# Splitting all four chunks of a cross layer into three fast matmuls, with a bank taken from the second layer's ring

## The chip, the cores and the metric

The kernel runs on one core of one Trainium2 chip. The metric is the time of one execution on the device in microseconds (us), median of the runs; less is better. The engines are named as the profile names them: PE (TensorE, matmuls; PEld are its weight loads), ACT (ScalarE), DVE (VectorE), POOL (GpSimd) and SP (which issues most DMAs).

## The reference, cut to what matters

1024 samples have 32 fields; each field is looked up in its own table and gives a row of 32 numbers (d). Two cross layers follow, for every sample and every d, and then a small tower:

```python
x0 = prev = e                                  # (1024, 32 fields, 32 d)
for W in (filter_0, filter_1):                 # (32*32, 128), (32*128, 128)
    z = einsum('bhd,bmd->bhmd', x0, prev).reshape(b, h * m, d)
    cur = relu(einsum('bpd,pn->bnd', z, W[0]))
    prev = cur; outs.append(cur)
z = sum(concatenate(outs, axis=1), axis=-1)    # (1024, 256)
h = relu(concatenate([z, dense_ctx], 1) @ W_top1 + b_top1)   # 272 -> 512
h = relu(h @ W_top2 + b_top2)                                # 512 -> 256
y = h @ W_top3                                               # 256 -> 1
```

## The kernel before, in words

The work is cut into 64 tiles `t`: 8 blocks of 128 samples, and in each block 8 tiles of four d (`T = 64`, `TPB = 8`). A tile has 512 columns (4 d times 128 samples).

**Layer 2** of a tile is 16 *pairs* `at` = 0 to 15, written by hand in this order on every engine. In a pair PE does group A (three 512-column matmuls into one bank of the ring `a_bank`) and group D (three into `d_bank`); each ring has 3 banks (`BANKS = 3`). The three matmuls of a group, L827 to L829, are one fp32 product split in two parts: high by high, high by low, low by high, all in the fast fp32r format. ACT multiplies A by a scalar per sample, four instructions of 128 columns (L432, `scaled`), which frees the A bank. DVE multiplies D by another scalar and adds `scaled`, four instructions (L691, `mixed`), which frees the D bank. POOL adds up the `mixed` pieces (L337) over a ring of 8 slots, ends a tile with two larger sums into `a_part`, and issues the indirect gathers (L333), four in each of the first 52 tiles or so. DVE adds the relu of `a_part` to `sum2` (L663).

**Layer 1** of tile t+1 is made between the pairs of tile t. Its input products are symmetric, so 1024 rows become four *chunks* of 128 products and one piece of 32 squares. DVE multiplies the base `x_bank` with a shifted copy (`products`, L610). Two chunks (`SPLIT = (0, 3)`) are split: ACT rounds the product to the high part (`z_hi`, L412), DVE subtracts (`z_lo`, L616), PE does three fast matmuls (L813 to L815). The other two (`PLAIN = (1, 2)`) are plain fp32 matmuls (L809; the trace records each as two). The squares are made for every tile by two ACT instructions and one DVE instruction (L419, L422, L623) into `z_stack`, which PE uses in one matmul (L818). All of it accumulates in `l1_bank`. ACT and DVE then make `p_hi` (L397) and `p_lo` (L629), without which PE cannot start tile t+1, and DVE adds the relu to `sum1` (L639). The eight PSUM banks are 3 + 3 + `l1_bank` + `x_bank`.

The places of these steps are a table of pair numbers near the top, for example `L1_AT` (after which pair PE does which chunk), `Z_AT`, `HI3_AT`, `LO3_AT`, `P_AT`. The queues run in the order written and wait on semaphores. The rule that ties PE to ACT is `wait(pe, a_scaled, n + 1 - BANKS)`: group A number n needs group n - 3 to be read out. Once per block, tile 5 of 8 turns the gathered rows of the next block (transposes on PE, `turn_out` on ACT, L381), tile 6 copies the scalars (`keep_scalars`, L391), and DVE folds the sums of the block before (L647, L670 and others). The tower runs after tile 63 on two banks.

Of the kernel before, what the change touches and what calls it, by code (L numbers as in the profile page):

```python
# [22 lines left out]
F32 = mybir.dt.float32  # L23
F32R = mybir.dt.float32r
I32 = mybir.dt.int32
ALU = mybir.AluOpType
# [14 lines left out]
BANKS = 3  # L41
# [17 lines left out]
SQUARES = 2  # L59

SPLIT_HIGH_AT = ((3, 6), (0, 1, 2, 3, 4, 5, 6, 7))
SPLIT_LOW_AT, SPLIT_LOW_NEEDS = ((5, 8), (5, 8, 9)), (1, 2, 7, 8, 10)
FEATURES2_AT = 10
# [5 lines left out]
def build_cin_tower(nc, dense_t, ids, tables, w0_pairs, w0_swapped, w0_last, w1, wt1, bt1, wt2, bt2, wt3, out):  # L69
    ctx = ExitStack()  # L70
    with ctx:
# [10 lines left out]
        w0 = sb("w0", [P, len(PLAIN), N])  # L82
        w0h = sb("w0h", [P, len(SPLIT), N], F32R)
        w0l = sb("w0l", [P, len(SPLIT), N], F32R)
# [7 lines left out]
        z = sb("z", [P, len(PLAIN), C])  # L92
        z_hi = sb("z_hi", [P, len(SPLIT), C], F32R)
        z_lo = sb("z_lo", [P, len(SPLIT), C], F32R)
        rolled_base = sb("rolled_base", [P, 2, C])
# [22 lines left out]
        feat1h = sb("feat1h", [P, B], F32R)  # L118
        feat1l = sb("feat1l", [P, B], F32R)
        feat2h = sb("feat2h", [P, B], F32R)  # L120
        feat2l = sb("feat2l", [P, B], F32R)
# [6 lines left out]
        w0b = mixed_flat[:, CHUNKS * N:2 * CHUNKS * N]  # L128
        w0c = mixed_flat[0:F, 2 * CHUNKS * N:2 * CHUNKS * N + N]
# [54 lines left out]
        x_rows_out = sem("x_rows_out")  # L184
        loaded = [sem("loaded0"), sem("loaded1")]
# [22 lines left out]
        stack_ready = sem("stack_ready")  # L208
        l1_done = sem("l1_done")
# [29 lines left out]
        def bank_no(t, at):  # L239
            return (group_no(t, at) + FIRST_BANK) % BANKS  # L240
# [20 lines left out]
        def _(sp):  # L261
# [36 lines left out]
            for t in range(2, T):  # L298
                if t % TPB == 0:
                    write_x_rows(t // TPB)  # L300
                load(t)

            sp.wait_ge(d_added, PAIRS * (T - TPB))
            sp.wait_ge(e_ready, len(KEEP_AT) * BT)
            sp.wait_ge(turned, 2 * BT)
            sp.wait_ge(x_rows_out, 128 * BT)
            sp.dma_start(wt1_sb[:, :, :], wt1[0:2 * P, :].rearrange("(k p) n -> p k n", p=P)).then_inc(tower_in, 16)
            sp.dma_start(wt1_dense[:, :], wt1[2 * P:2 * P + DENSE, :]).then_inc(tower_in, 16)
            sp.dma_start(wt2_sb[:, :, :], wt2.rearrange("(k p) n -> p k n", p=P)).then_inc(tower_in, 16)

            sp.wait_ge(stack_ready, T - 1)
# [52 lines left out]
        def _(act):  # L364
            act.wait_ge(w0_summed, 1)
            for i, k in enumerate(SPLIT):
                nc.scalar.activation(w0h[:, i, :], w0_whole[:, k * N:(k + 1) * N], ACT.Copy)
# [31 lines left out]
            def base(t):  # L399

                act.wait_ge(loaded[t % 2], loads_of(t))
                act.wait_ge(stack_ready, t)
                if (t - 2) % TPB == TURN_TILE and (t - 2) // TPB + 1 < BT:
                    act.wait_ge(turned_out, 2 * ((t - 2) // TPB + 2))
                nc.scalar.activation(x_bank[:, :], xb[:, t % 2, 0, :], ACT.Copy).then_inc(base_in_psum, 1)

            def high_part(t, k):
# [15 lines left out]

            def tile(t):
                act.wait_ge(e_ready, kept(t))
                for at in range(PAIRS):
# [3 lines left out]
                    for h in range(HG):  # L430
                        field = j * F + 2 * HG * g + h
                        last = nc.scalar.activation(scaled[:, at % (2 * HALF), h * N:(h + 1) * N],  # L432
                                                    a_bank[bank_no(t, at)][:, h, :], ACT.Copy,
# [4 lines left out]
                    if t // TPB + 1 < BT:  # L438
                        b = t // TPB + 1
                        if t % TPB == TURN_TILE and at == TURN_AT[0] + 1:  # L440
                            turn_out(b, 0, l1_bank[:, :])
                        if t % TPB == TURN_TILE and at == TURN_AT[1] + 1:
                            turn_out(b, 1, x_bank[:, :])
                        if t % TPB == TURN_TILE + 1 and at in KEEP_AT:
                            keep_scalars(b, KEEP_AT.index(at))
                    if t + 1 < T:
                        if at == HI3_AT:
                            high_part(t + 1, 3)
                        if at in SQUARE_AT:
                            square(t + 1, SQUARE_AT.index(at))  # L450
                        if at == P_AT:
                            layer1_out(t + 1)
                    if t + 2 < T:
                        if at == BASE_AT:
                            base(t + 2)
                        if at == HI0_AT:
                            high_part(t + 2, 0)
# [513 lines left out]
```

## Time and profile before

| what | value |
|---|---|
| time, median of 3 runs | 1720.62 us (1718.74 to 1721.94) |
| the profiled execution: its time, its span | 1721.52 us, 1719.5 us |
| PE busy | 1663.9 us, 97% |
| DVE busy | 1546.8 us, 90% |
| POOL busy | 1496.5 us, 87% |
| ACT busy | 1407.3 us, 82% |
| granted TensorE clock | full (9 or more tenths) in all 40 slices |

The span is the time from the first instruction to the last. A busy share says how much of it an engine was working, not whether anything waited for it. A matmul's recorded length includes the way through the array, so back-to-back matmuls overlap in the record; the distance between two starts is the cost of one.

### The profile page before, as it was taken

How to read it: one execution, taken by the hardware profiler on the slowest of the kernel's cores; microseconds unless marked ns; L12 is line 12 of the kernel's file. 1: busy time of each engine (PE TensorE's matmuls, PEld its weight loads, DVE VectorE, ACT ScalarE, POOL GpSimd, SP SyncE). 2: the span in 40 equal slices, each digit the busy share in tenths (PEclk: the TensorE clock that was granted, in tenths of full speed). 3: DMA queues.
4: the chain of work that ended last, by engine and by line, in shares of the span. 5: the costliest groups of instructions: out<-in, count | busy, mean ns of one | idle time of the engine just before them, and what ended most of it. 6: DMA issues, size and time to landing. Idle time of an engine off the chain costs nothing.

```text
span 1719.5 us, 28370 instructions
## 1 busy us (share of the span) xinstructions
PE 1663.9 (97%) x7072; PEld 1315.5 (77%) x7072; DVE 1546.8 (90%) x4820; ACT 1407.3 (82%) x4605; POOL 1496.5 (87%) x1158
## 2 busy tenths in 40 slices
PE   0999999999999999999999999999999999999998
PEld 0777877877877877787777787787787778778775
DVE  2799989999999999999999999999999999999894
ACT  4788888888878888888888888888888888888894
POOL 7799998999989989999989999999998997787782
PEclk9999999999999999999999999999999999999999
DMA  3311221212211121111221122121211112111100
GB/s 76 80 48 58 55 74 53 65 49 67 65 51 48 65 74 48 60 62 37 83 65 47 52 61 74 47 64 58 64 60 58 49 55 80 45 49 62 58 1 1
DMA packets 66945, 97.52 MB, mean 57 GB/s; under 512 B 8602, under 2 KB 25530, under 8 KB 66779
## 3 DMA queue, kind: packets, MB, share of 16 engines
q1 hardware_dynamic: 58586, 91.49, 15.3%
q0 software_dynamic: 8192, 4.21, 2.9%
q8 instruction: 56, 0.92, 0.2%
q14 instruction: 111, 0.90, 0.1%
HBM read 89.38 MB, written 6.30 MB: 56 GB/s over the span
## 4 chain that ended last, share of the span: by engine, by line
PE 95%; POOL 2%; ACT 2%; issue 1%; DVE 0%; DMA 0%; DVEq 0%; ACTq 0%
PE d_bank L827 14%; PE a_bank L827 13%; PE a_bank L828 13%; PE a_bank L829 13%; PE d_bank L829 13%; PE d_bank L828 13%; PE l_bank L809 6%; POOL landing L333 2%; PE l_bank L813 2%; PE l_bank L814 2%; PE l_bank L815 2%; PE l_bank L818 1%; ACT scaled L432 1%; PE a_bank L921 1%; PE a_bank L910 0%
## 5 line engine op out<-in xcount | busy, mean ns | idle before, releaser
L432 ACT ACTIVATE scaled<-a_bank,e_ring 128x128 f32<-128x128 f32 x4096 | 1168.5, 380 | 242.2 <-PE a_bank L829 235.2
L691 DVE SCALAR_TENSOR_TENSOR mixed<-d_bank,e_ring,scaled 128x128 f32<-128x128 f32 x4096 | 1128.6, 346 | 108.8 <-ACT scaled L432 106.0
L337 POOL TENSOR_TENSOR pair<-mixed 128x512 f32<-128x512 f32 x512 | 660.3, 1304 | 121.6 <-DVE mixed L691 106.8
L827 PE MATMUL a_bank<-w1h,p_hi 128*128 128x512 f32 x1024 | 452.2, 442 | 0.0
L827 PE MATMUL d_bank<-w1h,p_hi 128*128 128x512 f32 x1024 | 402.3, 393 | 4.2 <-DVE mixed L691 4.2
L828 PE MATMUL a_bank<-w1l,p_hi 128*128 128x512 f32 x1024 | 399.8, 390 | 0.0
L829 PE MATMUL a_bank<-w1h,p_lo 128*128 128x512 f32 x1024 | 399.7, 390 | 0.0
L829 PE MATMUL d_bank<-w1h,p_lo 128*128 128x512 f32 x1024 | 399.2, 390 | 0.0
L828 PE MATMUL d_bank<-w1l,p_hi 128*128 128x512 f32 x1024 | 398.9, 390 | 0.0
L337 POOL TENSOR_TENSOR a_sum<-pair 128x512 f32<-128x512 f32 x256 | 343.3, 1341 | 20.1
L333 POOL DMA_INDIRECT landing<-in_tbl,ids_all x256 | 254.4, 994 | 46.8 <-issue 14.9
L828 PEld LDWEIGHTS a_bank<-w1l,p_hi 128*128 128x128 f32 x1024 | 192.6, 188 | 65.2 <-issue 30.3
L827 PEld LDWEIGHTS a_bank<-w1h,p_hi 128*128 128x128 f32 x1024 | 192.4, 188 | 64.9 <-issue 30.4
L827 PEld LDWEIGHTS d_bank<-w1h,p_hi 128*128 128x128 f32 x1024 | 192.2, 188 | 58.2 <-DVE mixed L691 18.1
L829 PEld LDWEIGHTS a_bank<-w1h,p_lo 128*128 128x128 f32 x1024 | 192.1, 188 | 41.8
L829 PEld LDWEIGHTS d_bank<-w1h,p_lo 128*128 128x128 f32 x1024 | 192.2, 188 | 40.3
L828 PEld LDWEIGHTS d_bank<-w1l,p_hi 128*128 128x128 f32 x1024 | 192.2, 188 | 39.5
L337 POOL TENSOR_TENSOR a_sum<-a_sum 128x1024 f32<-128x1024 f32 x64 | 154.8, 2418 | 1.9
L809 PE MATMUL l_bank<-z,w 128*128 128x512 f32 x256 | 130.7, 592 | 0.7 <-issue 0.7
L337 POOL TENSOR_TENSOR a_part<-a_sum 128x512 f32<-128x512 f32 x64 | 83.1, 1298 | 5.0
L610 DVE TENSOR_TENSOR z<-x_bank,xb 128x512 f32<-128x512 f32 x124 | 85.1, 687 | 0.0
L663 DVE SCALAR_TENSOR_TENSOR sum<-a_part,sum 128x512 f32<-128x512 f32 x56 | 65.9, 1177 | 0.0
(135 smaller groups left out, 1092.7 us busy)
## 6 DMA issues: line engine op xcount, KB each, us to landing
xb<-x_rows SPq DMA_DIRECT2D x310, 256.0 KB
landing<-in_tbl,ids_all POOLq DMA_INDIRECT x256, 3.1
x_rows<-x_t SPq DMA_DIRECT2D x32, 128.0 KB
x_rows<-x_t SPq DMA_DIRECT2D x32, 64.0 KB
landing<-in_wt SPq DMA_DIRECT2D x1, 512.0 KB, 6.4
e_ring<-in_wt SPq DMA_DIRECT2D x1, 512.0 KB, 11.3
mixed<-in_w_pairs SPq DMA_DIRECT2D x1, 256.0 KB, 3.3
mixed<-in_w_swapped SPq DMA_DIRECT2D x1, 256.0 KB, 2.9
```

The costliest lines, as they stand in the source:

```text
L333: nc.gpsimd.indirect_dma_start(landing[b % 2][:, f, :], None, tables[f], bass.IndirectOffsetOnAxis(ap=ids_all[:, b, f:f + 1], axis=0)).the ...
L337: nc.gpsimd.tensor_tensor(out_, in0, in1, ALU.add).then_inc(pool_summed, 1)
L432: last = nc.scalar.activation(scaled[:, at % (2 * HALF), h * N:(h + 1) * N], a_bank[bank_no(t, at)][:, h, :], ACT.Copy, scale=e_ring[:, t ...
L610: nc.vector.tensor_tensor(to, one, other, ALU.mult).then_inc(z_ready, 1)
L663: nc.vector.scalar_tensor_tensor(out=sum2[:, :], in0=new, scalar=0.0, in1=sum2[:, :], op0=ALU.max, op1=ALU.add).then_inc(combined, 1)
L691: last = nc.vector.scalar_tensor_tensor(out=mixed[:, slot, cols], in0=d_bank[bank_no(t, at)][:, h, :], scalar=e_ring[:, t % (2 * TPB), fie ...
L809: nc.tensor.matmul(l1_bank[:, :], w0[:, i, :], z[:, i, :], start=first, stop=False)
L813: nc.tensor.matmul(l1_bank[:, :], w0h[:, i, :], z_hi[:, i, :], start=first, stop=False)
L814: nc.tensor.matmul(l1_bank[:, :], w0l[:, i, :], z_hi[:, i, :], start=False, stop=False)
L827: nc.tensor.matmul(o, p_hi[:, par, cols], hi, start=True, stop=False)
L828: nc.tensor.matmul(o, p_hi[:, par, cols], lo, start=False, stop=False)
L829: return nc.tensor.matmul(o, p_lo[:, par, cols], hi, start=False, stop=True)
```

## The change

All four chunks are now split (`z_hi`, `z_lo`, three fast matmuls each). The products of chunks 0 to 2 go through a PSUM bank of their own, `z_bank`, those of chunk 3 still through `x_bank`. The bank comes from layer 2: the A ring has two banks, the D ring keeps three. The squares are made once for four tiles (128 rows at once, in `l1_bank` as scratch) and carried to `z_stack` by three small DMAs per tile on SP's queue. ACT makes the relu of layer 2 from `a_part` into `z_bank`, and DVE adds it from there. The preparation of the tower's weights is spread over tiles 58 to 63, and the tower uses four banks.

```diff
-BANKS = 3
+A_BANKS, D_BANKS = 2, 3
-SPLIT = (0, 3)
-PLAIN = (1, 2)
-L1_AT = {6: 0, 7: 1, 8: 2, 9: 3, 10: 4}
+Z0_AT, HI0_AT, LO0_AT = 14, 0, 0
+Z_AT, HI_AT, LO_AT = (1, 4, 7), (3, 6, 9), (3, 6, 9)
+L1_AT = {3: (0,), 5: (1,), 8: (2,), 11: (3, 4)}
+P_AT, P_LO_AT, SUM1_AT, BASE_AT, SUM2_AT = 12, 12, 13, 13, 10
+SQUARES_TILE, SQUARES_AT = FOUR - 2, 15
+FOLD1_AT, FOLD2_AT = (2, 5), (2, 5)
+TURN_TILE, TURN_AT, TURN_OUT_AT = TPB - 3, (0, 11), (1, 12)
...
+        def product_place(t, k):
+            if t == 0:
+                return spread_bank[0][k]
+            if t == 1:
+                return xb[:, 1, k + 1, :]
+            return x_bank[:, :] if k == CHUNKS - 1 else z_bank[:, :]
...
+            def square_four(n, t):
+                act.wait_ge(four_in, 16 * (n + 1))
+                act.wait_ge(sum1_added, t + 1 if t == 0 else t + 2)
+                nc.scalar.activation(l1_bank[:, :], x_four[:, :], ACT.Square).then_inc(four_squared, 1)
...
+                nc.scalar.activation(sq_hi[:, :], x_four[:, :], ACT.Square).then_inc(four_squared, 1)
...
+            def relu_layer2(t):
+                act.wait_ge(pool_summed, pool_steps(t, POOL_OPS))
+                act.wait_ge(z_lo_ready, CHUNKS * (t + 3) - 1 if t + 2 < T else CHUNKS * T)
+                nc.scalar.activation(z_bank[:, :], a_part[:, t % 2, :, :].rearrange(flat), ACT.Relu).then_inc(relued, 1)
...
+            def stack(t):
+                par, rows = t % 2, slice(F * (t % FOUR), F * (t % FOUR + 1))
+                sp.wait_ge(four_split, t // FOUR + 1)
+                wait(sp, l1_done, t - 1)
+                for q, part in enumerate((sq_hi, sq_lo, sq_hi)):
+                    sp.dma_start(z_stack[F * q:F * (q + 1), par, :].bitcast(F32),
+                                 part[rows, :].bitcast(F32)).then_inc(stacked[par], 16)
...
-                    wait(pe, a_scaled, n + 1 - BANKS)
+                    wait(pe, a_scaled, n + 1 - A_BANKS)
...
-            pe.wait_ge(a_scaled, PAIRS * T)
+            pe.wait_ge(combined, T - 1)
```

PE's queue, layer 1 of the next tile, before: the end of group D of pair 7 with the second chunk behind it, and pair 8.

```order
L829 MATMUL d_bank<-w1h,p_lo 128x512
L809 MATMUL l_bank<-z,w 128x512
L827 MATMUL a_bank<-w1h,p_hi 128x512
L828 MATMUL a_bank<-w1l,p_hi 128x512
L829 MATMUL a_bank<-w1h,p_lo 128x512
```

The same queue after the change, at pair 11, where the last chunk and the squares stand.

```order
L904 MATMUL d_bank<-w1h,p_lo 128x512
L885 MATMUL l_bank<-z_hi,w0h 128x512
L886 MATMUL l_bank<-z_hi,w0l 128x512
L887 MATMUL l_bank<-z_lo,w0h 128x512
L893 MATMUL l_bank<-z_stack,w_stack 128x512
L902 MATMUL a_bank<-w1h,p_hi 128x512
```

One plain matmul per plain chunk has become three fast ones, and the squares' matmul follows the fourth chunk at once.

ACT's queue before, from the copy of the base (after pair 13) to `p_hi` of the next tile (after pair 11); x8 are two pairs.

```order
L405 ACTIVATE x_bank<-xb 128x512
L432 ACTIVATE scaled<-a_bank,e_ring 128x128 x8
L412 ACTIVATE z_hi<-l_bank 128x512
L432 ACTIVATE scaled<-a_bank,e_ring 128x128 x24
L412 ACTIVATE z_hi<-x_bank 128x512
L432 ACTIVATE scaled<-a_bank,e_ring 128x128 x8
L419 ACTIVATE x_bank<-xb 32x512
L432 ACTIVATE scaled<-a_bank,e_ring 128x128 x4
L422 ACTIVATE z_stack<-xb 96x512
L432 ACTIVATE scaled<-a_bank,e_ring 128x128 x12
L397 ACTIVATE p_hi<-l_bank 128x512
```

The same stretch after the change, at a tile with squares (one in four; the others lack the L474 and L478 rows), up to the third `z_hi`.

```order
L462 ACTIVATE x_bank<-xb 128x512
L502 ACTIVATE scaled<-a_bank,e_ring 128x128 x8
L474 ACTIVATE l_bank<-x_four 128x512
L478 ACTIVATE sq_hi<-x_four 128x512
L502 ACTIVATE scaled<-a_bank,e_ring 128x128 x4
L468 ACTIVATE z_hi<-z_bank 128x512
L502 ACTIVATE scaled<-a_bank,e_ring 128x128 x12
L468 ACTIVATE z_hi<-z_bank 128x512
L502 ACTIVATE scaled<-a_bank,e_ring 128x128 x12
L468 ACTIVATE z_hi<-z_bank 128x512
```

A `z_hi` now stands after pairs 0, 3, 6 and 9, and every fourth tile has two squares back to back between pair 15 and pair 0.

DVE's queue after the change, from the first product (after pair 14) to the last `z_lo` (after pair 9) of a tile without squares.

```order
L675 TENSOR_TENSOR z_bank<-x_bank,xb 128x512
L764 SCALAR_TENSOR_TENSOR mixed<-d_bank,e_ring,scaled 128x128 x8
L680 TENSOR_TENSOR z_lo<-z_bank,z_hi 128x512
L764 SCALAR_TENSOR_TENSOR mixed<-d_bank,e_ring,scaled 128x128 x4
L675 TENSOR_TENSOR z_bank<-x_bank,xb 128x512
L764 SCALAR_TENSOR_TENSOR mixed<-d_bank,e_ring,scaled 128x128 x8
L680 TENSOR_TENSOR z_lo<-z_bank,z_hi 128x512
L764 SCALAR_TENSOR_TENSOR mixed<-d_bank,e_ring,scaled 128x128 x4
L675 TENSOR_TENSOR z_bank<-x_bank,xb 128x512
```

Product and `z_lo` alternate over the one bank: each product waits in the queue until the `z_lo` before it has left `z_bank`. Before, products stood after pairs 13, 0, 2 and 3 and only two `z_lo` followed, after pairs 15 and 5.

## Rows read from the trace of the kernel before

**Rows 1.** The page: busy time and share of each engine, instructions

```profile
PE 1663.9 (97%) x7072; PEld 1315.5 (77%) x7072; DVE 1546.8 (90%) x4820; ACT 1407.3 (82%) x4605; POOL 1496.5 (87%) x1158
```

**Rows 2.** The page: the chain that ended last, by engine

```profile
PE 95%; POOL 2%; ACT 2%; issue 1%; DVE 0%; DMA 0%; DVEq 0%; ACTq 0%
```

**Rows 3.** The waits: engine and line, releaser, us, times, longest

```profile
ACT scaled L432 <- PE a_bank L829: 235.2, 518, 2.2
```

**Rows 4.** PE's timeline, squares' matmul, once per tile: start, length, what

```profile
862.27 0.40 PE L818 MATMUL l_bank<-z_stack,w_stack 96*128 96x512 f32 x1
887.42 0.40 PE L818 MATMUL l_bank<-z_stack,w_stack 96*128 96x512 f32 x1
914.28 0.40 PE L818 MATMUL l_bank<-z_stack,w_stack 96*128 96x512 f32 x1
```

**Rows 5.** PE's timeline: group A of pair 0 and of pair 2, one tile

```profile
844.18 0.39 PE L827 MATMUL a_bank<-w1h,p_hi 128*128 128x512 f32 x1
846.90 0.39 PE L827 MATMUL a_bank<-w1h,p_hi 128*128 128x512 f32 x1
```

**Rows 6.** ACT's timeline: start, length, what [idle before it <-releaser]

```profile
847.78 1.15 ACT L432 ACTIVATE scaled<-a_bank,e_ring 128x128 f32<-128x128 f32 x4 [0.22 <-PE a_bank L829]
...
857.50 1.15 ACT L432 ACTIVATE scaled<-a_bank,e_ring 128x128 f32<-128x128 f32 x4 [0.48 <-PE a_bank L829]
...
867.83 2.16 ACT L432 ACTIVATE scaled<-a_bank,e_ring 128x128 f32<-128x128 f32 x8
869.86 0.62 ACT L412 ACTIVATE z_hi<-l_bank 128x512 fp32r<-128x512 f32 x1
870.34 2.37 ACT L432 ACTIVATE scaled<-a_bank,e_ring 128x128 f32<-128x128 f32 x8
```

**Rows 7.** DVE's timeline: one wait for ACT, and a `z_lo` between two pairs

```profile
858.78 1.13 DVE L691 SCALAR_TENSOR_TENSOR mixed<-d_bank,e_ring,scaled 128x128 f32<-128x128 f32 x4 [0.96 <-ACT scaled L432]
...
897.72 1.11 DVE L691 SCALAR_TENSOR_TENSOR mixed<-d_bank,e_ring,scaled 128x128 f32<-128x128 f32 x4
898.76 0.68 DVE L616 TENSOR_TENSOR z_lo<-l_bank,z_hi 128x512 fp32r<-128x512 f32 x1
899.36 1.11 DVE L691 SCALAR_TENSOR_TENSOR mixed<-d_bank,e_ring,scaled 128x128 f32<-128x128 f32 x4
```

**Rows 8.** PE's timeline: the D group released by the last of these

```profile
900.52 0.50 PE L827 MATMUL d_bank<-w1h,p_hi 128*128 128x512 f32 x1
900.86 0.39 PE L828 MATMUL d_bank<-w1l,p_hi 128*128 128x512 f32 x1
```

**Rows 9.** POOL's timeline: first adds of two tiles, the only long wait between

```profile
854.36 2.53 POOL L337 TENSOR_TENSOR pair<-mixed 128x512 f32<-128x512 f32 x2
...
871.79 1.29 POOL L337 TENSOR_TENSOR pair<-mixed 128x512 f32<-128x512 f32 x1 [0.44 <-DVE mixed L691]
...
879.50 2.52 POOL L337 TENSOR_TENSOR pair<-mixed 128x512 f32<-128x512 f32 x2
```

**Rows 10.** DVE's groups, forms apart: count, busy us, mean ns, idle

```profile
L663 DVE SCALAR_TENSOR_TENSOR sum<-a_part,sum 128x512 f32<-128x512 f32 x56 | 65.9, 1177 | 0.0
L639 DVE SCALAR_TENSOR_TENSOR sum<-l_bank,sum 128x512 f32<-128x512 f32 x64 | 43.6, 681 | 0.0
L670 DVE TENSOR_TENSOR fold<-sum 128x256 f32<-128x256 f32 x8 | 7.6, 949 | 0.0
```

**Rows 11.** The page's DMA issues: the slowest landing of 512 KB, us

```profile
e_ring<-in_wt SPq DMA_DIRECT2D x1, 512.0 KB, 11.3
```

**Rows 12.** PE's timeline: first matmul of tile 0 and of tile 63

```profile
56.64 0.48 PE L827 MATMUL a_bank<-w1h,p_hi 128*128 128x512 f32 x1
...
1655.81 0.39 PE L827 MATMUL a_bank<-w1h,p_hi 128*128 128x512 f32 x1
```

**Rows 13.** PE's timeline: a wait in tile 63, and the tower's first matmul

```profile
1676.28 0.50 PE L827 MATMUL d_bank<-w1h,p_hi 128*128 128x512 f32 x1 [1.75 <-DVE mixed L691]
...
1684.13 0.50 PE L907 MATMUL a_bank<-z_stack,wd_stack 96*128 96x512 f32 x1 [0.55 <-ACT scaled L432]
```

More of the change, by code:

```diff
@@ L91, in build_cin_tower @@
         xb = sb("xb", [P, 2, CHUNKS + 1, C])
[L92 to L95, printed above, removed]
+        x_four = sb("x_four", [FOUR * F, C])
+        sq_hi = sb("sq_hi", [FOUR * F, C], F32R)
+        sq_lo = sb("sq_lo", [FOUR * F, C], F32R)
+        z_hi = sb("z_hi", [P, CHUNKS, C], F32R)
+        z_lo = sb("z_lo", [P, CHUNKS, C], F32R)
         z_stack = sb("z_stack", [3 * F, 2, C], F32R)
@@ L365, in _ @@
             act.wait_ge(w0_summed, 1)
-            for i, k in enumerate(SPLIT):
-                nc.scalar.activation(w0h[:, i, :], w0_whole[:, k * N:(k + 1) * N], ACT.Copy)
+            nc.scalar.activation(w0h[:, :, :].rearrange(flat), w0_whole, ACT.Copy)
             for q in range(2):
@@ L437, in tile @@
                         keep_scalars(0, KEEP_AT.index(at))
[L438 to L445, printed above, removed]
+                    if turns_in(t) and at == TURN_OUT_AT[0]:
+                        turn_out(t // TPB + 1, 0, l1_bank[:, :])
@@ L446, in tile @@
+                    if turns_in(t) and at == TURN_OUT_AT[1]:
+                        turn_out(t // TPB + 1, 1, x_bank[:, :])
+                    if t // TPB + 1 < BT and t % TPB == TURN_TILE + 1 and at in KEEP_AT:
+                        keep_scalars(t // TPB + 1, KEEP_AT.index(at))
                     if t + 1 < T:
[L447 to L450, printed above, removed]
+                        if at == HI0_AT and t > 0:
+                            high_part(t + 1, 0)
+                        if at in HI_AT:
+                            high_part(t + 1, HI_AT.index(at) + 1)
@@ L461, in tile @@
+                    if t + 2 < T and at == BASE_AT:
+                        base(t + 2)
+                    if squares_in(t) is not None and at == (1 if t == 0 else SQUARES_AT):
+                        square_four(squares_in(t), t)
+                    for k in SPLIT_HIGH_AT.get((t, at), ()):
+                        split_high(k)
+                    if t + 1 == T and at == FEATURES2_AT - 2:
                         features2_high(0)
@@ L594, in products @@
                     dve.wait_ge(spread, t * (CHUNKS + 1) + k + 2)
-                    one, other = spread_bank[k], xb[:, t, 0, :]
+                    one, other = spread_bank[t][k], xb[:, t, 0, :]
                 else:
@@ L610, in products @@
-                nc.vector.tensor_tensor(to, one, other, ALU.mult).then_inc(z_ready, 1)
+                    if k == CHUNKS - 1:
+                        dve.wait_ge(z_ready, CHUNKS * t + k)
+                    else:
+                        dve.wait_ge(z_lo_ready, CHUNKS * t + k if k else CHUNKS * (t - 1) + CHUNKS - 1)
+                        if k == 0:
+                            wait(dve, combined, t - 2)
+                nc.vector.tensor_tensor(product_place(t, k), one, other, ALU.mult).then_inc(z_ready, 1)
@@ L655, in sum_layer2 @@
             def sum_layer2(t):
-                dve.wait_ge(pool_summed, pool_steps(t, POOL_OPS))
-                new = a_part[:, t % 2, :, :].rearrange(flat)
+                if t + 1 < T:
+                    dve.wait_ge(relued, t + 1)
+                    new = z_bank[:, :]
+                else:
+                    dve.wait_ge(pool_summed, pool_steps(t, POOL_OPS))
+                    new = a_part[:, t % 2, :, :].rearrange(flat)
                 if t % TPB == 0:
@@ L759, in _ @@
                 products(0, k)
-            for k in SPLIT:
+            for k in range(CHUNKS):
                 low_product(0, k)
-            stack_low(0)
+            stack_low_first()
             low_part(0)
@@ L858, in tile @@
                         turn_features(0)
[L859 removed]
+                    if turns_in(t):
                         b = t // TPB + 1
```

317 lines of the change are left out of this document (167 added, 150 removed).

## The prediction

> **What bounds the kernel now.** I read the page first: PE is busy 97% of the span, DVE 90%, POOL 87%, ACT 82% [rows 1]. Busy shares alone don't say who waits, so the chain that ended last comes second: 95% of it is PE [rows 2]. The waits say the same from the other side: ACT stands idle 235.2 us, always for group A of PE [rows 3]. Third, the timeline. The squares' matmul comes once per tile, and from 862.27 to 887.42 is 25.15 us [rows 4]. Groups A of pair 0 and pair 2 start 2.72 us apart, twelve fast matmuls without a gap: 0.2267 us each, a pair 1.36 us [rows 5]. A tile has 96 + 6 + 1 = 103 fast matmuls, 23.35 us; the 1.80 us left are the two plain chunks, so a plain chunk costs 0.90 us. Nothing else is in a regular tile: PE never waits in it. The exception shows at 914.28: a tile of 26.86 us, 1.71 us over, when DVE folds [rows 4]; four blocks have such a tile.
>
> **What the change takes from PE.** A plain chunk of 0.90 us becomes 3 x 0.2267 = 0.68 us, twice per tile. A tile is then 109 fast matmuls, 24.71 us instead of 25.15: over the 63 intervals between tile starts **-27.7 us**. The rest of the work is what the shorter cover costs.
> The Trainium skill, "FP8 and Floating Point Precision", section TensorE Precision Notes, gives true fp32 four passes through the array. By it a plain chunk would be 4 x 0.2267 = 0.907 us and the saving 28.6 us; the trace nearly agrees, and its 27.7 stands.
>
> **How late may ACT be, with two A banks?** Let s(k) be the start of group A of pair k. ACT starts on it 0.88 us later (846.90 to 847.78), takes 1.15 us [rows 5, 6]; DVE's end at 899.36 + 1.11 = 900.47 let PE run as if from 900.86 - 0.2267 = 900.63, so a release costs 0.16 us [rows 7, 8], and I take the same for ACT. Group A of pair k+2 stands 2.72 us behind, so ACT may be 2.72 - 0.88 - 1.15 - 0.16 = 0.53 us late; with three banks it was 1.89. ACT's pair costs 1.015 us (867.83 to 869.86, two pairs), an operation put between costs 0.48 [rows 6]; I take 0.5. A pair with one adds 0.15 us of lateness, a pair without takes 0.34 away, and each layer-1 chunk of PE takes 0.68 more. A single operation therefore costs nothing: `z_hi` after 0, 3, 6, 9, the relu after 10 (with `z_hi` at 9: 0.3), `p_hi` at 12 and the base at 13 (0.3) stay under 0.53. Two places don't:
> - Squares, one tile in four, 15 times: two operations after pair 15, 1.015 + 1.0 - 1.36 = 0.66 late, then `z_hi` behind pair 0, 0.81. PE loses 0.81 - 0.53 = 0.28 us.
> - Turned rows, seven times: `turn_out` now stands beside `p_hi` at 12 and the base follows at 13. The same sum, 0.28 us, **+2.0 us**.
>
> **How late may DVE be?** DVE can start a pair when ACT's `scaled` is there: 857.50 + 1.15 to 858.78 is 0.13 us, so at s(k) + 2.16 [rows 6, 7]. A pair costs 1.04, an operation between 0.60 (897.72, 898.76, 899.36) [rows 7]: a pair with one adds 0.28 of lateness, without one it takes 0.32 off. D keeps three banks and may be about 1.3 late, so no D group waits. What is close is the split: `z_lo` of chunks 1, 2, 3 is made after pairs 3, 6, 9, and PE wants it after pairs 5, 8, 11. A punctual DVE has it there at 2.16 + 1.04 + 0.68 + 0.16 = 4.04 us after s(k), and PE comes at 3 x 1.36 = 4.08 (chunks 2, 3) or, with chunk 0 between, 4.76 (chunk 1). Lateness is zero after pair 11 (PE does 0.91 us of layer 1 there); operations at 12, 13, 14 make 0.84, pair 15 takes it to 0.52, `z_lo` and product at 0 and 1 raise it to 1.08, and pair 3 sees 0.76. So chunk 1 is 0.76 + 4.04 - 4.76 = 0.04 us late, chunks 2 and 3 are punctual (after pairs 5 and 8 a chunk's 0.68 us clears the lateness). **+2.5 us** over 63 tiles. With `z_lo` of the squares at 15, DVE is 0.60 later, less PE's own 0.28: 0.32 more at chunk 1. Squares in all 0.60 us, 15 times, **+9.0 us**.
> - Folds: they move to pairs 2 and 5. The first is 949 ns [rows 10] and falls right ahead of chunk 1, with nothing to cover it: about 0.87 us; the other layer's fold, in the next tile, and the second steps I put at 0.7 together. 1.6 us a block, seven blocks, 11.2, against about 8 before (four times 1.71 [rows 4] and a little in two other blocks): **+3 us**.
> - The tower's low weights after pair 15 of tiles 58 to 61: 0.60 each [rows 7], **+2.4 us**.
>
> **What I cost at nothing.** DVE's relu-sum took 1177 ns with both inputs in SBUF, while the same form with one in PSUM takes 681 [rows 10]; the saving falls at pair 10, and pair 11 clears DVE anyway. It helps POOL: from 854.36 to 879.50 POOL waits only 0.44 us, so its tile is 24.70 us of work [rows 9], exactly PE's new tile.
> The Trainium skill, "SBUF — State Buffer", section "SBUF: two separate sides", calls the port pair of DVE and GpSimd an exclusive lock that a DVE operation with two SBUF inputs takes for its whole length. By it the relu-sum stops blocking POOL, but the folds and the tower's low weights still meet POOL's adds, and each could wait for one of about 1.3 us (two take 2.53 [rows 9]): 5 us for the weights where the sum above has 2.4. The 1177 against 681 ns agree with the rule.
> The squares' DMAs hang on SP between loads. After the split of four squares, some 3 us into the tile, PE's use comes after pair 11, at about 16.3 + 2 + 0.7 = 19 us. Even 512 KB landed in 11.3 us [rows 11], and these are three of 64 KB. If that cover were gone, PE would stop at the squares' matmul by what is missing, one tile in four.
>
> **The ends.** Tile 63 has no layer 1. It took from 1655.81 to the tower's 1684.13, 28.3 us [rows 12, 13], for 96 x 0.2267 + 0.35 (transposes) = 22.1 us of work: the rest are waits such as the 1.75 us for DVE, busy with the tower's weights, and 0.55 for the last `scaled` [rows 13]. Half of that preparation moves to earlier tiles, the last wait is gone; I leave 1.5 us of waits: 23.6, **-4.7 us**. At the head two more `z_lo` of 0.60 stand ahead of `p_lo`, +1.2, and in tile 0 the second A bank is busy until the third product of tile 1 is made, +1.0: **+2.2 us** (bounds 1 and 4).
>
> **Sum.** -27.7 + 2.0 + 2.5 + 9.0 + 3.0 + 2.4 - 4.7 + 2.2 = -11.3 us. The profiled execution took 1721.52 us (span 1719.5), 0.9 over the median of 1720.62; 1721.5 - 11.3 = 1710.2, and on the median **1709.3 us**. Changes under 0.2% (3.4 us) can't be told from none.
>
> **Rivals.**
> - *The cover is better than I think* (the release from ACT is shorter than from DVE, the folds don't meet POOL): squares and turns at 0.15 each, folds as before. -27.7 + 3.3 + 2.5 - 4.7 + 2.2 = -24: 1697 us. For it: none of the A waits is in the trace, the 0.16 is borrowed. Against: DVE's chain is measured. 0.20.
> - *POOL becomes the bound.* It has 24.70 us per tile while it gathers [rows 9], and PE's tile is 24.71. If its relief doesn't come, each fold and each of its own delays is kept, not caught up: 52 tiles x 0.07 = 4 us more, 1713 us. It would show as DVE waiting for POOL at pair 8. Against: 1177 to 681 ns. 0.08.
> - *The chunks come late* (slower). `z_lo` has 0.04 us to spare at chunks 2 and 3, and none at chunk 1. If the way product, `z_hi`, `z_lo` takes 0.15 us longer than these rows make it, PE stops three times a tile, 0.15 + 0.11 + 0.11 = 0.37 us, 23 us over the kernel: 1732 us. It decides from 0.23 us per tile ((11.3 + 3.4) / 63), which is 0.1 us per chunk. For it: ACT waits for the product at pairs 0 and 3 nearly to the tenth. Against: every duration in it is from rows that vary little. 0.15.
> - *Between these*, lateness of 0.13 to 0.23 us a tile: no change, 1717 to 1724. 0.12.
>
> **Chances.** Forecast (1703 to 1717) 0.45. Faster 0.45 + 0.20 + 0.08 = 0.73, same 0.12, slower 0.15. The range 1695 to 1725 takes in the better cover and the no-change case, the bounds of the head, and the weights by the lock; it leaves out some 0.05 below and 0.13 above.
>
> **What would show it.** PE: 24.7 to 24.8 us between squares' matmuls in regular tiles (0.04 lost at chunk 1), about 0.6 more every fourth tile, half for ACT's `scaled` and half for `z_lo`; fold tiles near 1.6 us a block; tile 63 near 23.6 us. ACT's idle shrinks, DVE's waits for `scaled` too. The prediction is wrong if PE waits for `z_lo` in every tile by more than 0.1, if it waits for ACT in regular tiles, if DVE waits for POOL, or if the squares' matmul waits for a DMA.

## The result: 1756.6 us, 2.2% slower, where 1709.3 was forecast

| | before | after |
|---|---|---|
| time, median (range) | 1719.68 us (4 runs) | 1756.59 us (1756.23 to 1757.43, 4 runs) |
| ratio to before, 95% interval | | 1.0216 (1.0198 to 1.0233) |
| span of the profiled execution | 1719.5 us | 1754.7 us |
| PE busy / matmuls | 1663.9 us / 7072 | 1666.0 us / 7200 |

The forecast's range ended at 1725. The slowdown is clear of the noise; whether it is over 2% is not, as the interval starts just below. In the page after, PE has hardly more busy time than before [rows 1], but only 79% of the chain lies on it, and 14% on DVE [rows 2]:

```profile
PE 1666.0 (95%) x7200; PEld 1344.2 (77%) x7200; DVE 1588.9 (91%) x4900; ACT 1425.4 (81%) x4703; POOL 1476.7 (84%) x1158
...
PE 79%; DVE 14%; issue 3%; POOL 2%; ACT 1%; DMA 0%; DVEq 0%; ACTq 0%
```

The waits name what stops PE. Before, PE's own wait for `z_lo` was 0.3 us, once; now it is 33.6:

```profile
PEld l_bank L885 <- DVE z_lo L680: 48.5, 43, 2.6
PE l_bank L885 <- DVE z_lo L680: 33.6, 28, 2.1
```

28 waits are few for 63 tiles with three such chunks each, so they belong to few tiles. PE's timeline, the squares' matmul once per tile, shows which (these answer to [rows 4]):

```profile
858.48 0.40 PE L893 MATMUL l_bank<-z_stack,w_stack 96*128 96x512 f32 x1
883.82 0.40 PE L893 MATMUL l_bank<-z_stack,w_stack 96*128 96x512 f32 x1
908.62 0.40 PE L893 MATMUL l_bank<-z_stack,w_stack 96*128 96x512 f32 x1
937.27 0.40 PE L893 MATMUL l_bank<-z_stack,w_stack 96*128 96x512 f32 x1
965.17 0.40 PE L893 MATMUL l_bank<-z_stack,w_stack 96*128 96x512 f32 x1
990.59 0.40 PE L893 MATMUL l_bank<-z_stack,w_stack 96*128 96x512 f32 x1
1015.36 0.40 PE L893 MATMUL l_bank<-z_stack,w_stack 96*128 96x512 f32 x1
```

The third row less the second is a regular tile, 24.80 us, what was forecast. Then come two tiles of 28.65 and 27.90 us: those in which DVE folds. The next, 25.42, holds a split of squares. Seven blocks have such a pair of fold tiles. All fourteen together are 45.1 us over the regular 24.79; the fold tiles of before were 8.0 us over their 25.15.

Inside the first of the two, DVE's timeline shows a fold of 2.35 us between two pairs, and the second step of the fold later at 1.07:

```profile
920.23 1.11 DVE L764 SCALAR_TENSOR_TENSOR mixed<-d_bank,e_ring,scaled 128x128 f32<-128x128 f32 x4
921.26 2.35 DVE L743 TENSOR_TENSOR fold<-sum 128x256 f32<-128x256 f32 x1
923.54 1.11 DVE L764 SCALAR_TENSOR_TENSOR mixed<-d_bank,e_ring,scaled 128x128 f32<-128x128 f32 x4
924.57 0.67 DVE L680 TENSOR_TENSOR z_lo<-z_bank,z_hi 128x512 fp32r<-128x512 f32 x1
...
927.84 1.07 DVE L747 TENSOR_TENSOR feat_rows<-fold 128x128 f32<-128x128 f32 x1
```

POOL's timeline over the same microseconds:

```profile
919.94 0.96 POOL L391 DMA_INDIRECT landing<-in_tbl,ids_all  x1
920.91 2.41 POOL L395 TENSOR_TENSOR a_sum<-a_sum 128x1024 f32<-128x1024 f32 x1
923.40 1.34 POOL L395 TENSOR_TENSOR a_part<-a_sum 128x512 f32<-128x512 f32 x1
```

POOL's longest add starts 0.35 us ahead of the fold and ends at 923.32; the fold ends at 923.61, 0.29 behind it. A fold that meets nothing takes 0.41 us, the shortest of the eight. The rest of the 2.35 fits a wait until POOL's add is over; the experiments test it. The Trainium skill, "SBUF — State Buffer", section "SBUF: two separate sides", has this rule: a DVE operation with two inputs in SBUF and a GpSimd operation that reads SBUF exclude each other for the whole instruction. The trace agrees, 2.35 us for 0.41.

PE's timeline: it comes for chunk 1 at 923.16, waits 1.98 us for `z_lo`, runs five matmuls at full pace, and then its pitch goes from 0.23 to 0.43 us:

```profile
922.93 0.39 PE L904 MATMUL d_bank<-w1h,p_lo 128*128 128x512 f32 x1
925.30 0.50 PE L885 MATMUL l_bank<-z_hi,w0h 128*128 128x512 f32 x1 [1.98 <-DVE z_lo L680]
...
926.59 0.63 PE L904 MATMUL a_bank<-w1h,p_lo 128*128 128x512 f32 x1
927.01 0.63 PE L902 MATMUL d_bank<-w1h,p_hi 128*128 128x512 f32 x1
...
930.00 0.40 PE L903 MATMUL d_bank<-w1l,p_hi 128*128 128x512 f32 x1
```

The windows of that stretch (window, its length, busy of PE, PEld, DVE, ACT, POOL, then the granted clock) say why: it is at the lower of its two levels, 0.50 of full speed.

```profile
926.00:927.00 1.00, 1.00 (x5) 0.78 (x4) 1.00 (x4) 0.00 (x0) 1.00 (x2) 0.79 0.00 0
927.00:928.00 1.00, 1.00 (x4) 0.79 (x3) 1.00 (x5) 0.75 (x3) 0.92 (x2) 0.50 0.00 0
...
929.00:930.00 1.00, 1.00 (x4) 0.71 (x3) 1.00 (x5) 0.19 (x1) 0.98 (x2) 0.51 0.00 0
930.00:931.00 1.00, 1.00 (x6) 0.82 (x5) 0.54 (x1) 0.95 (x4) 1.00 (x1) 1.00 0.06 16
```

So this tile's 28.65 less 24.79 = 3.86 us are 1.98 of waiting and some 1.6 of half clock (eight matmuls at 0.43 for 0.23); the 0.3 left I do not place. In the next tile, PE waits 1.98 and then 0.57 us, for the other layer's fold and its second step; there the clock stays up, and the tile is 3.11 us over. Twelve of the fourteen fold tiles have a first wait of 2.0 to 2.1 us, and six of these twelve have such a spell of half clock behind it. The two of the last block, where the fold takes 1.29 us, wait 0.93 and 0.92 us and have none.

DVE's groups, forms apart, answer to [rows 10]. The relu-sum now reads PSUM and takes 679 ns, as forecast; the folds take twice what the row of before had:

```profile
L736 DVE SCALAR_TENSOR_TENSOR sum<-z_bank,sum 128x512 f32<-128x512 f32 x55 | 37.3, 679 | 0.0
L743 DVE TENSOR_TENSOR fold<-sum 128x256 f32<-128x256 f32 x8 | 16.0, 1994 | 0.0
L716 DVE TENSOR_TENSOR fold<-sum 128x256 f32<-128x256 f32 x8 | 15.8, 1976 | 0.0
```

The ends, by PE's timeline: two waits ahead of tile 0, its start, one wait in it, the start of tile 63, and the tower's first matmul. They answer to [rows 12, 13].

```profile
52.11 0.47 PE L885 MATMUL l_bank<-z_hi,w0h 128*128 128x512 f32 x1 [1.99 <-DVE z_lo L680]
53.77 0.80 PE L885 MATMUL l_bank<-z_hi,w0h 128*128 128x512 f32 x1 [0.60 <-DVE z_lo L680]
...
60.98 0.47 PE L902 MATMUL a_bank<-w1h,p_hi 128*128 128x512 f32 x1
...
68.60 0.47 PE L885 MATMUL l_bank<-z_hi,w0h 128*128 128x512 f32 x1 [1.91 <-issue]
...
1692.62 0.39 PE L902 MATMUL a_bank<-w1h,p_hi 128*128 128x512 f32 x1
...
1718.12 0.40 PE L983 MATMUL z_bank<-z_stack,wd_stack 96*128 96x512 f32 x1
```

Tile 0 starts 4.3 us later than before. Behind both of the long waits (1.99 and 1.91) PE's pitch is again 0.43 us, up to 58.6 and from 69.8 to 73. The wait at 68.60 is put down to nothing; it is for `sq_lo` of the first squares, whose split holds `l1_bank`, and the experiment that moves this split bears that out.

With these rows the whole difference can be laid out, each term beside its forecast (us, after less before):

| term | forecast | measured | measured from |
|---|---|---|---|
| 63 tiles, with chunk 1's lateness | -25.2 | -22.7 | 63 x (24.79 - 25.15) |
| turned rows, 7 blocks | +2.0 | +2.2 | two intervals of a block |
| squares, 15 tiles | +9.0 | +8.7 | 15 x (25.37 - 24.79) |
| folds | +3.0 | **+37.1** | 45.1 - 8.0 |
| tower's low weights | +2.4 | +3.1 | last four intervals |
| up to tile 0 | +1.2 | +4.3 | 60.98 - 56.64 |
| inside tile 0 | +1.0 | +4.1 | what is left from 60.98 to 1692.62 |
| tile 63 | -4.7 | -2.8 | 25.5 for 28.3 |
| tower to the end | 0 | +1.2 | 36.6 for 35.4 |
| sum | -11.3 | +35.2 | spans: 1754.7 - 1719.5 = 35.2 |

### The profile page after: what moved, and what is told of

The parts are those of the page before. It is cut to its first block, busy times and chain, and to the rows that moved or that the text cites. A ratio compares the mean times of both kernels' runs of the same rounds, so it can differ in the third digit from the quotient of the medians.

```text
span 1754.7 us, 29315 instructions
## 1 busy us (share of the span) xinstructions
PE 1666.0 (95%) x7200; PEld 1344.2 (77%) x7200; DVE 1588.9 (91%) x4900; ACT 1425.4 (81%) x4703; POOL 1476.7 (84%) x1158
## 4 chain that ended last, share of the span: by engine, by line
PE 79%; DVE 14%; issue 3%; POOL 2%; ACT 1%; DMA 0%; DVEq 0%; ACTq 0%
PE a_bank L902 12%; PE a_bank L904 11%; PE a_bank L903 11%; PE d_bank L902 11%; PE d_bank L903 11%; PE d_bank L904 11%; DVE mixed L764 9%; PE l_bank L885 4%; PE l_bank L887 3%; PE l_bank L886 3%; POOL landing L391 2%; DVE z_lo L680 2%; DVE z_bank L675 1%; ACT scaled L502 1%; PE l_bank L893 1%
## 5 line engine op out<-in xcount | busy, mean ns | idle before, releaser
L902 PE MATMUL a_bank<-w1h,p_hi 128*128 128x512 f32 x1024 | 407.6, 398 | 0.4 <-ACT scaled L502 0.4
L395 POOL TENSOR_TENSOR a_sum<-pair 128x512 f32<-128x512 f32 x256 | 331.9, 1297 | 20.1
L391 POOL DMA_INDIRECT landing<-in_tbl,ids_all x256 | 246.7, 964 | 47.1 <-issue 15.9
L885 PE MATMUL l_bank<-z_hi,w0h 128*128 128x512 f32 x256 | 105.8, 413 | 35.6 <-DVE z_lo L680 33.6
L675 DVE TENSOR_TENSOR z_bank<-x_bank,xb 128x512 f32<-128x512 f32 x186 | 127.4, 685 | 0.0
L680 DVE TENSOR_TENSOR z_lo<-z_bank,z_hi 128x512 fp32r<-128x512 f32 x186 | 126.0, 677 | 0.0
L468 ACT ACTIVATE z_hi<-z_bank 128x512 fp32r<-128x512 f32 x186 | 115.2, 619 | 5.0 <-DVE z_bank L675 4.9
```

Of the source, the lines that this page charges most:

```text
L391: nc.gpsimd.indirect_dma_start(landing[b % 2][:, f, :], None, tables[f], bass.IndirectOffsetOnAxis(ap=ids_all[:, b, f:f + 1], axis=0)).the ...
L395: nc.gpsimd.tensor_tensor(out_, in0, in1, ALU.add).then_inc(pool_summed, 1)
L468: nc.scalar.activation(z_hi[:, k, :], product_place(t, k), ACT.Copy).then_inc(z_hi_ready, 1)
L675: nc.vector.tensor_tensor(product_place(t, k), one, other, ALU.mult).then_inc(z_ready, 1)
L680: nc.vector.tensor_tensor(z_lo[:, k, :], product_place(t, k), z_hi[:, k, :].bitcast(F32), ALU.subtract).then_inc(z_lo_ready, 1)
L885: nc.tensor.matmul(l1_bank[:, :], w0h[:, k, :], z_hi[:, k, :], start=k == 0, stop=False)
```

## The experiments

All ratios are to the kernel before, on the same chip and in the same session. Unless it says otherwise, a kernel is the changed one with the edit shown.

**Folds of one operation, late in the tile.** Each fold becomes one `tensor_reduce`, with a single input in SBUF, and stands behind pair 11: layer 2 in tile 0 of the next block, layer 1 in tile 1, the clearing of `sum1` in tile 3.

```
-    fold: two tensor_tensor, behind pairs 2 and 5 of tiles 1 (layer 2) and 2 (layer 1)
+    nc.vector.tensor_reduce(feat2_rows[:, b, :], sum2[:, :].rearrange("p (j n) -> p n j", n=N),
+                            mybir.AxisListType.X, ALU.add).then_inc(rows_folded, 1)
...
+                    if t > 0 and t % TPB == 0 and at == 11:
+                        fold_layer2(t // TPB - 1, 0)
+                    if t > TPB and t % TPB in (1, 3) and at == 11:
+                        fold_layer1(t // TPB - 1, 0 if t % TPB == 1 else 1)
```

> The changed kernel, but each fold is one reduction over four strided pieces (one SBUF input) behind pair 11, layer 2 in tile 0 of a block, layer 1 in tile 1, and the clearing of the sums is a memset in tile 3. Theory (the folds are what costs: DVE waits for POOL's 2.4 us add inside a fold with two SBUF inputs, PE waits 1.98 us for z_lo behind it, and its clock falls to half after some of these waits): the 14 fold tiles lose their excess over 24.8 us, 45 us in sum, so 1756.6 - 45 = 1711.6 us, folds 0.6 us long, granted clock of the tiles 1.00. Rival (the two A banks and the tight z chain cost the time, the folds only show it): over 1740 us, with PE waiting for ACT or z_lo elsewhere.

Measured: 1713.35 us (1712.3 to 1717.46, 6 runs), ratio 0.9967 (0.9954 to 0.998). Fold tiles are 25.0 to 25.1 us. The whole 2.2% was in the folds: 43.2 us went with them. The reduction is 1.10 us long, not 0.6, but it doesn't stretch where POOL adds beside it. One reduction stands for both steps of a fold, and a memset for the copy that cleared `sum1`; these parts of the edit have no run of their own. DVE's reduction, then POOL's adds of the same time:

```profile
891.67 1.10 DVE L741 TENSOR_REDUCE feat_rows<-sum 128x128 f32<-128x512 f32 x1
```

```profile
889.07 1.29 POOL L395 TENSOR_TENSOR a_sum<-pair 128x512 f32<-128x512 f32 x1
...
891.49 2.55 POOL L395 TENSOR_TENSOR pair<-mixed 128x512 f32<-128x512 f32 x2
```

The edit changes the operation and the place; the next two take these apart.

**The same reductions at the old place.** Behind pair 2 of tiles 1 and 2, the clearing behind pair 5 of tile 2.

```
-                    if t > 0 and t % TPB == 0 and at == 11:
...
+                    if t > TPB and t % TPB == 1 and at in FOLD2_AT:
+                        fold_layer2(t // TPB - 1, FOLD2_AT.index(at))
```

> The same reductions with one SBUF input, but at the places of the changed kernel (behind pair 2 of tiles 1 and 2, the clearing behind pair 5 of tile 2). Theory of the lock: a reduction of 0.6 us, right ahead of chunk 1 with no cover, costs PE 0.6 us a fold tile and brings no clock drop: 14 x 0.6 = 8 us over the kernel with late reductions, 1720 us. Rival (the place alone is wrong, any DVE operation there waits for POOL): reductions of about 2 us and 1750 us or more.

Measured: 1724.24 us (1721.91 to 1726.38, 7 runs), ratio 1.0028 (1.0017 to 1.004). Fold tiles are 25.8 us, 1.0 over a regular one instead of 3.2 on average, with no spell of half clock in them. The operation, at the same place, brings 32.4 of the 43.2 us, the dropped second step included. It stands beside the same add of POOL as the fold of 2.35 us did; DVE's reduction, then POOL's add:

```profile
906.49 1.08 DVE L741 TENSOR_REDUCE feat_rows<-sum 128x128 f32<-128x512 f32 x1
```

```profile
906.14 2.43 POOL L395 TENSOR_TENSOR a_sum<-a_sum 128x1024 f32<-128x1024 f32 x1
```

The 1.0 us left per fold tile is the place: 1.1 us right ahead of `z_lo` of chunk 1, uncovered but for 0.1.

**The own folds, late.** The two-input folds of the change, behind pairs 11 and 15.

```
+                    if t > 0 and t % TPB == 0 and at in (11, 15):
+                        fold_layer2(t // TPB - 1, (11, 15).index(at))
+                    if t > TPB and t % TPB == 1 and at in (11, 15):
+                        fold_layer1(t // TPB - 1, (11, 15).index(at))
```

> The changed kernel's own folds, two additions with two SBUF inputs each, moved behind pairs 11 and 15 (layer 2 in tile 0, layer 1 in tile 1 of a block). Theory of the lock: there POOL runs additions of 1.3 us, so a fold takes 0.4 to 1.7 us instead of 2.35, and the first meets the 0.91 us of layer 1 that PE does behind pair 11: about 1.2 us lost per fold tile, 17 us in sum over the kernel with late reductions: 1729 us, clock mostly 1.00. Rival (only the place mattered, not the two inputs): 1712 us, as with late reductions.

Measured: 1734.27 us (1733.6 to 1737.38, 4 runs), ratio 1.0095 (1.0077 to 1.0113). The place alone brings 22.3 us. But both accounts missed: the rival had 1712 us, and my theory had folds of 0.4 to 1.7 us there and 1729 us. In six of the seven blocks they are no shorter than before, 2.5 to 2.7 us. DVE's fold, then POOL's adds:

```profile
898.45 2.57 DVE L743 TENSOR_TENSOR fold<-sum 128x256 f32<-128x256 f32 x1
```

```profile
895.76 1.30 POOL L395 TENSOR_TENSOR a_sum<-pair 128x512 f32<-128x512 f32 x1
897.20 0.96 POOL L391 DMA_INDIRECT landing<-in_tbl,ids_all  x1
898.18 2.54 POOL L395 TENSOR_TENSOR pair<-mixed 128x512 f32<-128x512 f32 x2
```

Here POOL runs two adds of 1.3 us back to back, to 900.72, and the fold ends at 901.02: it got no turn between them. So here a fold waits not for one add but for a row of them. In the last block, where POOL gathers no more, the two folds take 0.42 us and their tiles 25.0 and 25.3. The lateness outlives pair 11's cover: the other fold tiles are 26.8 and 27.0 us, and in them PE waits again for `z_lo`, 0.4 to 0.5 us.

**Only the A ring.** The kernel before, with two A banks in place of three.

```
+A_RING = (2, 0)
...
-                    wait(pe, a_scaled, n + 1 - BANKS)
+                    wait(pe, a_scaled, n + 1 - len(A_RING))
```

> The kernel before with only one part of the change: group A's ring has two banks, the third lies idle. Theory (ACT may be 0.53 us late, a single operation adds 0.15, two in a row in a turned tile 0.28): 1720 to 1723 us, PE waits for ACT a few tenths seven times. Rival (two banks cost a wait in every tile): 1735 us or more.

Measured: 1719.67 us (1718.49 to 1721.33, 10 runs), ratio 1.0002 (0.9992 to 1.0011); PE waits for ACT twice, 0.8 us in all. In the kernel before, two A banks cost nothing that shows. That ACT's queue of the change costs little with them too is read from its own trace, where the squares' tiles are the ones that lose at group A (below).

**Squares through `z_bank`.** From here on the base is the kernel with the late reductions. The 25.4 us of a tile with squares and the wait in tile 0 are the largest losses left.

```
-                act.wait_ge(sum1_added, t + 1 if t == 0 else t + 2)
-                nc.scalar.activation(l1_bank[:, :], x_four[:, :], ACT.Square)   (behind pair 15)
+                wait(act, combined, t)
+                nc.scalar.activation(z_bank[:, :], x_four[:, :], ACT.Square)    (behind pair 11)
...
-                    if t > 0:
-                        pe.wait_ge(four_split, t // FOUR + 1)
```

> The late-reduction kernel (1713.35 us), but the squares of four tiles are split through z_bank in place of l1_bank: sq_hi behind pair 5, the square into PSUM and sq_lo behind pair 11, in tile 0 all behind pairs 1 and 2; in those tiles relu and sum of layer 2 stand behind pair 8. PE no longer waits for the split before chunk 0. Theory (the squares cost PE time because two of ACT's and one of DVE's operations stand in a row behind pair 15, next to z_hi, z_lo and the product; and in tile 0 because PE waits for l1_bank): the 15 tiles fall from 25.40 to about 24.9 us (-7.5 us), the wait of 1.91 us in tile 0 and the half clock behind it go (-3.9 us): 1702 us. Rival (the operations cost the same wherever they stand, and relu of layer 2 behind pair 8 waits for POOL's a_part): tiles stay near 25.4 us or lengthen, 1709 to 1716 us.

Measured: 1812.83 us (1811.06 to 1814.23, 4 runs), ratio 1.0549 (1.0532 to 1.0567). Neither theory had this. The waits name the cause, and ACT's timeline has the longest one:

```profile
ACT sq_hi L480 <- DMA x_four<-x_rows: 105.8, 15, 12.6
```

```profile
236.09 0.63 ACT L480 ACTIVATE sq_hi<-x_four 128x512 fp32r<-128x512 f32 x1 [12.58 <-DMA x_four<-x_rows]
```

I had moved `sq_hi` from behind pair 15 to behind pair 5 and costed the load's lead at nothing. It is issued at 222.00, behind the five loads of `xb`, and ACT can start at 236.09, 14 us later. In the seven tiles whose rows were just written to DRAM ACT waits 10.8 to 12.6 us for it, in the others 2.9 to 3.5.

**The head's order.** ACT makes `z_hi` 0 and 1 ahead of `turn_out`; DVE makes each `z_lo` right behind the next product.

```
+            for k in range(2):
+                high_part(0, k)
             turn_out(0, 1, first_turn[1])
...
+            products(0, 0)
+            for k in range(1, CHUNKS):
+                products(0, k)
+                low_product(0, k - 1)
+            low_product(0, CHUNKS - 1)
```

> The late-reduction kernel (1713.35 us), but at the head ACT makes z_hi of chunks 0 and 1 ahead of turn_out and the squares of tile 0 last, and DVE makes each z_lo right behind the next product. Theory (PE's waits of 1.99 and 0.72 us there come from this order, and the 4 us of half clock from those waits): layer 1 of tile 0 starts near 51.3 instead of 52.65 us, runs at full clock, tile 0 starts about 4.5 us earlier: 1709 us. Rival (the half clock there doesn't come from those waits, but from the sparse work of the head as a whole): tile 0 starts only 1 to 1.5 us earlier, the pitch behind is still near 0.43 us, 1712 us.

Measured: 1714.33 us (1709.81 to 1715.46, 8 runs), ratio 0.9971 (0.996 to 0.9982): no gain that shows beside the 0.9967 of its base. Tile 0 starts at 56.6 instead of 61.7 us, and the stretch ahead of it runs at full clock, which fits the theory on the waits. The size of the gain is uncertain: in the later profile of the same base kernel (the last run below) tile 0 starts at 58.8, with half clock for some 3.5 us ahead of it and not 6.8. And the gain comes back in tile 0, PE's timeline:

```profile
66.10 0.77 PE L881 MATMUL l_bank<-z_hi,w0h 128*128 128x512 f32 x1 [3.31 <-issue]
66.67 0.63 PE L882 MATMUL l_bank<-z_hi,w0l 128*128 128x512 f32 x1
```

PE waits 3.31 us there instead of 1.91, and pays half clock behind it. The base's 1.9 us wait was followed by half clock in one of its two profiles and not in the other.

**Squares and head together.** Both edits on the same base.

> Both edits together on the late-reduction kernel (squares through z_bank, new order at the head). If the two don't meet: 1713.35 - 11.4 - 4.5 = 1697.5 us. Rival (PE, started earlier in tile 0, meets ACT and DVE there, and the head's gain is given back): 1702 us, as with the squares alone.

Measured: 1812.69 us (1810.77 to 1813.04, 4 runs), ratio 1.0545 (1.0527 to 1.0562). The waits for `x_four` cover everything else, so it tells nothing on how the two meet.

**Squares placed by when their load lands.** In tile 0 behind pair 4, in eight tiles `sq_hi` behind pair 7 and the rest behind 11, in the seven tiles with late rows as in the change.

```
+        def squares_at(t):
+            return (4, 4) if t == 0 else (7, 11) if through_z(t) else (15, 15)
+
+        def sum2_at(t):
+            return 8 if t > 0 and through_z(t) else SUM2_AT
```

> The late-reduction kernel (1713.35 us) with the squares of four tiles split through z_bank, placed by when x_four is there: in tile 0 behind pair 4, in the eight tiles 2, 10, ... 58 sq_hi behind pair 7, square and sq_lo behind pair 11 (relu and sum of layer 2 there behind pair 8), and in the seven tiles 6, 14, ... 54, whose x_four lands some 12 us behind pair 5, as before behind pair 15 through l1_bank. Theory (the 99 us of the first try were ACT's wait for x_four alone, and squares that stand apart cost about a tenth): the eight tiles fall from 25.40 to 24.9 us (-4.0 us), tile 0's wait for the split and its half clock go (-3.9 us), 1705.5 us. Rival (the squares' place is not what costs; what is moved from pair 15 is paid at pairs 7 to 13, where z_hi, p_hi and the base stand): the eight tiles stay near 25.4, 1709 us or more.

Measured: 1707.05 us (1703.99 to 1708.2, 5 runs), ratio 0.9927 (0.9912 to 0.9942). Seven of the eight tiles fall from 25.4 to between 24.8 and 24.9 us (the eighth also has a tower weight, 25.3), the wait in tile 0 is gone with the half clock behind it. So the cost of the squares was the row of operations at pair 15, as the prediction had it, and the wait at 68.60 was theirs. Beside the base on the same chip (1712.46) it is 5.4 us less.

**The same with the head's order.**

> The same, with the new order at the head (z_hi 0 and 1 ahead of turn_out, squares of tile 0 last, each z_lo right behind the next product). The head order alone brought 6 us in its profile, but in tile 0 PE then waited 3.3 us for the split of the squares; here that wait has no ground. Theory: 1705.5 - 4.5 = 1701 us. Rival (PE, started earlier, waits in tile 0 for something else that comes late, as the rows of tile 2 or x_four): 1705 us.

Measured: 1703.03 us (1702.49 to 1703.63, 4 runs), ratio 0.9905 (0.989 to 0.992): 4.0 us below the kernel without it. This is the fastest version, 16 us under the kernel before. The chain is PE's again, 93%:

```profile
PE 93%; DVE 2%; POOL 2%; issue 1%; DMA 1%; ACT 1%; SPq 0%; DVEq 0%; ACTq 0%
```

**The base once more**, on the chip of the last two.

> The late-reduction kernel once more, unchanged, to compare the two others with it on one chip: 1713.4 us, between 1712 and 1717.

Measured: 1712.46 us (1711.9 to 1714.7, 6 runs), ratio 0.9965 (0.9953 to 0.9977).

## Why the prediction was wrong

**The step that failed is the price of the folds.** I took the mean of 949 ns from [rows 10], called the fold 0.87 us uncovered, the rest 0.7, and got 1.6 us a block, 11.2 in all. Measured: 6.4 us a block, 45.1 in all. Three things are in it:

- The row was the wrong witness. The 949 ns are four folds of 1.48 to 1.49 us and four of 0.41 to 0.42; the four long ones stand in the four tiles of 26.86 us, and each of them starts 0.1 us behind an add of POOL and ends 0.29 us behind its end. The other layer's folds of before had 524 ns on average. In the new place twelve of fourteen start beside POOL's `a_sum` add of 2.4 us and last 2.34 to 2.50. The prediction had the rule of the Trainium skill before it ("SBUF — State Buffer", "SBUF: two separate sides"), and used it for the tower's weights and the relu-sum. For the folds it gave a wait of "about 1.3 us" and then left even that out of the sum. With the rule and POOL's timeline of before, where that add starts some 6.3 us into a tile and the new fold some 7, the first fold would have come to about 2.3 us and not 0.9 (an estimate). The reductions at the same place bear it out: one input in SBUF, 1.08 us long beside the same add, and 32.4 us less.
- The cover was counted once. 1.9 us more on DVE right ahead of chunk 1 meets no slack at all: PE's 1.98 us. The second steps, put at a share of 0.7, took 1.0 us each and cost another 0.57 where they could be read.
- A wait of 2 us is not the end of it. In six fold tiles PE's clock fell to half behind the wait and cost some 1.6 us there, of which 0.7 to 1.1 remained at the tile's end (28.6 against 27.9 in the second tile of a block, against 27.55 and 27.77 in the first; part of it hides a later wait). The prediction had no such term.

None of the rivals was it. *The chunks come late* named the right wait, PE for `z_lo`, but as 0.37 us in each tile; in regular tiles all losses together are 0.08, and about 0.02 of them are at chunk 1. The chance of 0.15 on slower rested on the wrong mechanism.

**The head was too small.** +2.2 forecast, its upper bound 4, +8.4 measured: 4.3 up to tile 0, 4.1 in it. The waits were 2.6 and 1.9 us where I counted 1.2 and 1.0, and half clock came on top of both. With the new order at the head and squares that don't hold PE's bank, tile 0 starts at 56.6 us, as before, and all but some 1.4 us of the loss in tile 0 is gone too. How much of the head is half clock differs between executions of one kernel, as the two profiles of the base show.

**Tile 63 and the tower** were 1.9 and 1.2 us worse: waits of 1.13 and 0.58 us for DVE's `mixed` in tile 63, where I allowed 1.5 for all that is lost, and 1.01 and 0.73 for `w1l` in the tower, where I put nothing. No run changes them. But tile 63's second wait meets the same neighbours as the folds: a DVE operation with two SBUF inputs that starts 0.01 us behind an add of POOL. In the kernel with reductions at the old place it starts 0.01 us ahead of the add, takes 1.22 us, and POOL's two adds are the ones that stretch; PE's second wait is gone, and tile 63 takes 24.35 us instead of 25.5. After the change, then in that run:

```profile
1706.41 2.36 DVE L807 TENSOR_TENSOR z_stack<-xb,z_stack 16x1024 fp32r<-16x1024 f32 x1
1706.40 1.28 POOL L395 TENSOR_TENSOR pair<-mixed 128x512 f32<-128x512 f32 x1
```

```profile
1676.32 1.22 DVE L801 TENSOR_TENSOR z_stack<-xb,z_stack 16x1024 fp32r<-16x1024 f32 x1
1676.33 3.73 POOL L395 TENSOR_TENSOR pair<-mixed 128x512 f32<-128x512 f32 x2
```

**The regular tile** was 24.79 us for 24.75, 2.5 us over 63 tiles. Chunk 1 has some 0.02 of it; where the rest is lost is not shown.

**What held.** The plain chunk's 0.22 us, the turned rows (2.2 for 2.0), the squares (0.58 for 0.60 a tile; by the distances between PE's starts some 0.35 at groups A of pairs 2 and 3 and 0.2 at chunk 1, for 0.28 and 0.32), A's two banks, the relu-sum (679 for 681 ns), POOL not the bound, and the DMAs into `z_stack`, which nobody waits for in the change. The split of all four chunks does pay, by less than was forecast: with folds that meet nothing the kernel is 0.33% (0.20 to 0.46) faster than before, where 0.66% was forecast. With the squares spread out and the new head, both no part of the forecast, it is 0.95% (0.80 to 1.10).

## What to carry to other kernels

Before an operation moves, write down what the other engine on its port runs at the new place, and price it by its shortest time plus what is left of the neighbour's operations there, not by its mean at the old one; if that is long, give the operation one SBUF input or a PSUM input. A long operation stands where the engine has slack ahead of the next use, not right ahead of the value that the bottleneck waits for. And each move to an earlier place needs the landing time of its load.

## What the hardware showed beyond that

- A short wait of PE can cost twice, and does not always: six of the twelve waits of 2.0 to 2.1 us in fold tiles were followed by some 3.4 us at the lower clock level, in the one shown after five matmuls at full pace, six were not. At the head the same kernel had some 6.8 us of it in one execution and 3.5 in another. With gaps of 0.7 us in fold tiles (the reductions at the old place) it did not occur.
- A fold of 128x256 takes 0.41 us alone, and 2.57 where POOL's two adds of 1.3 run: it was not let in between them. A `tensor_reduce` of 128x512 into 128x128 took 1.04 to 1.11 us, beside POOL's adds and without them.
- A load of 256 KB issued behind five others of the same size released its reader 14 us after its issue.
